# A graph network of four layers on one core: the third layer's messages with loaded one-hot matrices, a product split between GpSimd and VectorE, and tile numbers read behind an add

## The chip, the cores and the metric

The kernel runs on one core of a Trainium2 chip. The metric is the device time of one execution in microseconds (us). The engines of the core are called PE (TensorE, matrix multiplication), DVE (VectorE), ACT (ScalarE), POOL (GpSimd) and SP (SyncE, which here only issues DMAs). Each runs its own list of instructions, and they wait for one another through semaphores.

## The reference

A graph of 1024 nodes with 512 numbers each and 17408 edges goes through four pairs of a message layer and a feed-forward layer. Each message layer gathers a row per edge, weights it, and sums the rows by the node that the edge leads to. What the change touches:

```python
x = x + _L0_gnn_ref(_layernorm(x), L0_gnn_weight, src, dst, edge_weight)
#   h = x @ weight.T ; msgs = edge_weight[:, None] * h[dst] ; out = segment_sum(msgs, src)
...
x = x + _L2_gnn_ref(_layernorm(x), src, dst, edge_attr_20, edge_weight, edge_attr_3, ...)
#   xs, xv = scalar part (128) and vector part (3 x 128) of the node rows, each times a matrix
#   sj, vj = xs[dst], xv[dst];  Yv = Y1 * direction of the edge
#   W = (softplus(f @ Wf1 + bf1) @ Wf2 + bf2) * edge_weight[:, None]      (a filter per edge)
#   o0a = sj*Y0 ; o0b = <vj, Yv> ; ova = sj x Yv ; ovb = vj*Y0             (1 + 1 + 3 + 3 blocks of 128)
#   agg = segment_sum([o0a, o0b, ova, ovb] * W, src)                       (8 x 128 numbers a node)
...
x = x + _L3_gnn_ref(_layernorm(x), src, dst, L3_gnn_W, L3_gnn_b)
```

The second layer and the fourth also sum gathered rows by node, as the first does; they differ in which end of the edge is gathered and in the weight.

## The kernel before, in words

**Chunks and one-hot matrices.** The edges are sorted into 8 tiles of 128 nodes and padded, which gives `CH` = 144 chunks of 128 edges; all edges of a chunk belong to one tile. A chunk is summed by node with a matrix product on PE: a one-hot matrix of 128 edges by 128 nodes (1, or the edge's weight, where the edge leads to the node) against the 128 rows of the edges. The result, in PSUM, is added by DVE to the tile's rows in SBUF. Which tile a chunk belongs to is data, so DVE reads eight tile numbers at a time from SBUF into registers (`tiles_of`, one TENSOR_LOAD) and uses them as an address offset.

**`aggregate`** does this for the first, second and fourth layer (stages l0a, l1a, l3a). For each chunk POOL issues an indirect DMA (a gather) of 128 rows, DVE makes the one-hot (`one_hot`), PE multiplies, and DVE adds (`add`). DVE and PE run loops of 16 chunks (`Fori`), so chunk numbers are register values there.

**`vector_messages`** is the third layer's stage t2, written out without loops. Its order within an engine is the order of the code. For chunk q:

- SP loads, a block of four chunks at a time into a ring of three blocks, the filters and edge records (`fil`, 1040 KB a block). A block is loaded when the block three earlier has been summed.
- POOL issues the gather of chunk q + 6 (`gather`, into a ring of eight), then makes 3 x 128 columns of the messages of chunk q (`vectors`: three vector blocks times one filter block).
- ACT scales the vector blocks by the direction (`products`, one chunk ahead) and, later, one message block by the direction (`scale`).
- DVE runs, in this order: `mix(q)` (two message blocks), the first and the second add of the dot product with `one_hot(q)` between them, `add(q - 2)` (1024 columns out of PSUM), and a last product that is called "outer" here, after the semaphore that it raises.
- PE multiplies the one-hot by the message in two halves of 512 columns.

`vectors(q)` waits for the second add of the dot product (`dotted`), PE waits for `vectors`, `scale` and outer, `mix(q)` waits until PE is done with chunk q - 4, and `gather(q + 6)` until PE is done with chunk q - 2. In the profile the lines are: mix L1869, first add L1891, one-hot L1875, second add L1894, add L1882, outer L1901, gather L1795, vectors L1805, PE L1856 and L1857.

Of the kernel before, what the change touches and what calls it, by code (L numbers as in the profile page):

```python
# [22 lines left out]
P = 128  # L23
# [112 lines left out]
class Shared:  # L136


    def __init__(self, nc, ctx):
        def sb(name, shape, dt=F32):  # L140
            return ctx.enter_context(nc.sbuf_tensor(name, shape, dt))

        def dram(name, shape):
            return nc.dram_tensor(name, shape, F32, kind="Internal").ap()

        self.X = sb("X", [P, NT, D])
        self.XL = sb("XL", [P, NT, D])
# [12 lines left out]
        self.by_dst = dram("by_dst", [SLOTS, RD])  # L160
        self.rows = dram("rows", [4 * N, D])
        self.slot = sb("slot", [P, 2, EP], I32)
# [662 lines left out]
def aggregate(nc, c, tag, order, rec, index, lo, weight, table, total, clear=False, ahead=None, dense=None):  # L825
# [4 lines left out]
    with Stage(nc, tag) as s:  # L830
        at = s.sb("at", [P, CH], I32)
        rows = [s.sb(f"rows{j}", [P, D]) for j in range(DEEP)]
        hot = [s.sb(f"hot{j}", [P, P]) for j in range(DEEP)]
# [4 lines left out]
        loaded = s.sem("loaded")  # L838
        flat = total[:, :, :].rearrange("p t d -> p (t d)")
# [3 lines left out]
        with nc.Block() as block:  # L843
# [23 lines left out]
            @block.vector  # L867
            def _(dve):
                dve.sem_inc(summed, DEEP)
                if clear:  # L870
                    dve.memset(flat, 0.0).then_inc(added, LEAD)
                else:
                    dve.sem_inc(added, LEAD)

                def one_hot(chunk, j):
                    dve.wait_ge(summed, chunk + 1)
                    low = rec[:, bass.ds(chunk, 1), lo:lo + 1].rearrange("p a b -> p (a b)")
                    if weight is None:
                        dve.tensor_scalar(hot[j][:], c.iota[:, 0:P], low, None, ALU.is_equal).then_inc(marked, 1)
                    else:  # L880
                        w = rec[:, bass.ds(chunk, 1), weight:weight + 1].rearrange("p a b -> p (a b)")
                        dve.tensor_scalar(hot[j][:], c.iota[:, 0:P], low, w,
                                          ALU.is_equal, ALU.mult).then_inc(marked, 1)

                def add(chunk, j, tiles):
                    tile = tiles[j % KNOWN]
                    dve.wait_ge(summed, DEEP + chunk + 1)
                    dve.wait_ge(added, LEAD + chunk)
                    there = flat[:, bass.ds(tile * D, D)]
                    dve.tensor_tensor(there, there, part[j % LEAD][:], ALU.add).then_inc(added, 1)  # L890

                for j in range(LEAD):
                    one_hot(j, j)
# [6 lines left out]
                for j in range(DEEP):  # L900
                    chunk = (LOOPS - 1) * DEEP + j
                    if chunk + LEAD < CH:
                        one_hot(chunk + LEAD, (j + LEAD) % DEEP)
                    if j % KNOWN == 0:
                        tiles = tiles_of(nc, c, dve, order, chunk)
                    add(chunk, j, tiles)

            @block.tensor
            def _(pe):
# [9 lines left out]
                def sums(i):  # L919
                    for j in range(DEEP):  # L920
# [4 lines left out]
                        pe.matmul(part[j % LEAD][:], hot[j][:], rows[j][:], start=True, stop=True)\  # L925
# [781 lines left out]
ADD_LAG = 2  # L1707

# [36 lines left out]
def vector_messages(nc, c, a, total, ahead):  # L1745
# [7 lines left out]
    with Stage(nc, "t2") as s:  # L1753
# [3 lines left out]
        hot = [s.sb(f"hot{j}", [P, P]) for j in range(MADE)]  # L1757
# [5 lines left out]
        placed, begun, mixed, marked, halved, dotted, outer, scaled, vectored, summed, added, loaded = (s.sem(n) for n in (  # L1763
            "placed", "begun", "mixed", "marked", "halved", "dotted", "outer", "scaled", "vectored", "summed", "added",
# [10 lines left out]
        def wait_filter(engine, q):  # L1775
            engine.wait_ge(filed[q // QUAD % BLOCKS], 16 * (q // QUAD // BLOCKS + 1))

        with nc.Block() as block:
            @block.sync
            def _(sp):  # L1780
                for b in range(CH // QUAD):
                    if b >= BLOCKS:
                        sp.wait_ge(summed, QUAD * (b - BLOCKS + 1))
                    sp.dma_start(fil[b % BLOCKS][:], table[:, b * QUAD:(b + 1) * QUAD, :])\
                        .then_inc(filed[b % BLOCKS], 16)
# [5 lines left out]
            def _(pool):  # L1791
# [7 lines left out]
                def vectors(q):  # L1799
# [5 lines left out]
                    pool.tensor_tensor(mess[k][:, VB:VB + 3 * P].rearrange("p (a f) -> p a f", a=3),  # L1805
                                       rows[q % RING][:, P:4 * P].rearrange("p (a f) -> p a f", a=3),
                                       filter_of(q)[:, 3 * P:4 * P].unsqueeze(1).to_broadcast([P, 3, P]),
# [39 lines left out]
            def _(pe):  # L1847
                for q in range(CH):
# [3 lines left out]
                    pe.wait_ge(marked, q + 1)  # L1852
# [3 lines left out]
                    pe.matmul(part[k][:, 0:D], hot[k][:], mess[k][:, P:P + D], start=True, stop=True)  # L1856
                    pe.matmul(part[k][:, D:2 * D], hot[k][:], mess[k][:, P + D:P + 2 * D], start=True, stop=True)\  # L1857
# [3 lines left out]
            def _(dve):  # L1861
# [12 lines left out]
                def one_hot(q):  # L1874
                    dve.tensor_scalar(hot[q % MADE][:], c.iota[:, 0:P], c.rec_s[:, q, S_LO:S_LO + 1],  # L1875
                                      c.rec_s[:, q, S_W:S_W + 1], ALU.is_equal, ALU.mult).then_inc(marked, 1)
# [8 lines left out]
                tiles = None  # L1885
                for q in range(CH + ADD_LAG):
                    d = dots[q % MADE]
                    if q < CH:
# [100 lines left out]
def layer0_messages(nc, c, a):  # L1989
# [5 lines left out]
    aggregate(nc, c, "l0a", 0, c.rec_s, S_OTHER, S_LO, S_W, c.rows[0:N, :], c.X)  # L1995
# [188 lines left out]
```

## Time and profile before

| | us |
|---|---|
| runs (3): median, lowest, highest | 2650.22, 2647.7, 2653.13 |
| the profiled execution: time, span | 2649.74, 2648.0 |
| busy in the span: PE, DVE, POOL, ACT | 2085.0, 1742.0, 1562.5, 656.6 |
| stage t2: its first and last mix start at | 1825.0, 2176.5 |
| stage l0a: its first and last gather are issued at | 242.8, 421.9 |

The span is what the trace covers, from the first instruction to the last; all positions in the text are microseconds from its start. A row of the timeline gives start, duration, engine, line, operation, tiles and shapes, and in brackets the idle time before it with what ended it. Busy time alone says little here, since the stages have different limits; each stage is read by itself.

### The profile page before, as it was taken

The numbers are of one execution on the slowest core, as the hardware profiler recorded it, in microseconds if no ns is written. First come the engines' busy times: TensorE is split into PE (matmuls) and PEld (weight loads), VectorE is DVE, ScalarE is ACT, GpSimd is POOL, SyncE is SP. The second block draws the span as 40 slices with busy tenths as digits, with TensorE's granted clock in tenths as the row PEclk, the third lists the DMA queues.
The fourth block names the chain that finished last, engine by engine and source line by source line (L and its number), as shares of the span: only waits on it lengthen the run. The fifth ranks groups of instructions, "written<-read, shape, count | busy, mean of one in ns | idle before, by whom it ended". The sixth has DMA issues, their size and how long they took to land. (4 is left out here: it accounts for less than half of the span.)

```text
span 2648.0 us, 23901 instructions
## 1 busy us (share of the span) xinstructions
PE 2085.0 (79%) x5190; PEld 892.6 (34%) x5190; DVE 1742.0 (66%) x4493; ACT 656.6 (25%) x1801; POOL 1562.5 (59%) x1563
## 2 busy tenths in 40 slices
PE   6986887877887879768999759485878777588975
PEld 3442223333433334334333224233222224233232
DVE  7765774588788887761176741526999992466853
ACT  3540001222222222220000010104777773010000
POOL 5774776677777777766677710004888870047720
PEclk9998999998989899998999979678999998799987
DMA  5556664499999999983277600005666640057711
GB/s 190 210 210 164 210 210 136 159 400 398 406 398 397 398 398 402 402 342 119 78 222 210 202 13 0 17 7 181 212 217 223 216 144 17 0 181 210 210 39 52
DMA packets 184319, 542.87 MB, mean 205 GB/s; under 512 B 47132, under 2 KB 49648, under 8 KB 179392
## 3 DMA queue, kind: packets, MB, share of 16 engines
q0 software_dynamic: 136080, 459.45, 48.9%
q1 hardware_dynamic: 48128, 82.20, 9.5%
q8 instruction: 38, 0.62, 0.1%
q14 instruction: 73, 0.60, 0.1%
HBM read 485.86 MB, written 55.69 MB: 205 GB/s over the span
## 5 line engine op out<-in xcount | busy, mean ns | idle before, releaser
L1563 POOL DMA_INDIRECT m0g_rows<-in_L_ffn_w_rows,m_memory x512 | 510.2, 997 | 167.4 <-issue 108.0
L1513 PE MATMUL m_out<-m0g_rows,m_diag 128*128 128x512 f32 x1024 | 494.3, 634 | 126.4 <-ACT m_diag L1463 126.3
L1657 DVE SCALAR_TENSOR_TENSOR m0g_rows<-XL,m0g_rows 128x512 f32<-128x512 f32 x512 | 336.0, 689 | 92.1 <-DMA m0g_rows<-in_L_ffn_w_rows,m_memory 89.5
L1513 PEld LDWEIGHTS m_out<-m0g_rows,m_diag 128*128 128x128 f32 x1024 | 198.6, 201 | 382.2 <-issue 205.1
L1463 ACT ACTIVATE m_diag<-ident,m_value 128x128 f32<-128x128 f32 x512 | 163.6, 390 | 493.8 <-DVE m_value L1663 493.8
L1856 PE MATMUL t_part<-t_mess,t_hot 128*128 128x512 f32 x288 | 159.4, 635 | 85.8 <-DVE t_mess L1901 68.4
L925 PE MATMUL l0a_part<-l0a_rows,l0a_hot 128*128 128x512 f32 x288 | 154.8, 634 | 48.0 <-DMA l0a_rows<-rows,l0a_at 42.9
L1795 POOL DMA_INDIRECT t_rows<-rows,t_at x144 | 165.2, 1147 | 29.6 <-issue 20.8
L1882 DVE TENSOR_TENSOR tg_total<-tg_total,t_part 128x1024 f32 x144 | 174.3, 1210 | 10.0 <-issue 6.9
L642 POOL DMA_INDIRECT by_dst<-loose_d,slot x136 | 133.2, 979 | 76.7 <-issue 40.2
L339 POOL DMA_INDIRECT by_src<-pre_ring,slot x136 | 133.9, 984 | 59.1 <-issue 39.6
L863 POOL DMA_INDIRECT l3a_rows<-rows,l3a_at x144 | 140.0, 973 | 43.9 <-PE l3a_part L925 27.7
L863 POOL DMA_INDIRECT l1a_rows<-rows,l1a_at x144 | 140.0, 972 | 44.0 <-PE l1a_part L925 25.6
L1836 ACT ACTIVATE t_mess<-t_mess,rec_s 128x128 f32<-128x128 f32 x432 | 142.0, 391 | 83.9 <-DVE t_mess L1869 83.9
L863 POOL DMA_INDIRECT l0a_rows<-rows,l0a_at x144 | 136.5, 948 | 44.0 <-PE l0a_part L925 33.5
L925 PE MATMUL l3a_part<-l3a_rows,l3a_hot 128*128 128x512 f32 x288 | 145.4, 619 | 16.8 <-DMA l3a_rows<-rows,l3a_at 12.2
L1805 POOL TENSOR_TENSOR t_mess<-t_rows,t_fil 128x384 f32<-128x384 f32 x144 | 145.4, 1010 | 21.6 <-DVE t_dots L1894 19.3
L925 PE MATMUL l1a_part<-l1a_rows,l1a_hot 128*128 128x512 f32 x288 | 143.3, 617 | 16.7 <-DMA l1a_rows<-rows,l1a_at 10.9
L1857 PE MATMUL t_part<-t_mess,t_hot 128*128 128x512 f32 x288 | 148.1, 596 | 0.0
L1827 ACT ACTIVATE t_dots<-t_rows,rec_s 128x128 f32<-128x128 f32 x432 | 139.8, 386 | 12.7 <-DMA t_rows<-rows,t_at 12.7
L420 PE MATMUL pre_fps<-pre_wf,pre_hid 128*128 128x512 f32 x272 | 127.3, 612 | 18.7 <-DVE pre_ring L576 18.1
L890 DVE TENSOR_TENSOR l3g_agg<-l3g_agg,l3a_part 128x512 f32 x144 | 99.1, 688 | 46.2 <-PE l3a_part L925 43.8
(394 smaller groups left out, 3067.0 us busy)
## 6 DMA issues: line engine op xcount, KB each, us to landing
t_fil<-by_src SPq DMA_DIRECT2D x36, 1040.0 KB, 5.8
m0g_rows<-in_L_ffn_w_rows,m_memory POOLq DMA_INDIRECT x512, 6.3
rows<-l1t_row SPq DMA_DIRECT2D x32, 256.0 KB, 2.0
l1w_w<-in_L_gnn_W_rel SPq DMA_DIRECT2D x4, 1024.0 KB, 9.7
l1h_w<-in_L_gnn_W_ffn SPq DMA_DIRECT2D x2, 2048.0 KB, 7.3
l0a_rows<-rows,l0a_at POOLq DMA_INDIRECT x144, 3.6
l1a_rows<-rows,l1a_at POOLq DMA_INDIRECT x144, 3.7
t_rows<-rows,t_at POOLq DMA_INDIRECT x144, 4.0
```

The lines of the kernel that those rows point to most:

```text
L863: pool.indirect_dma_start(rows[q % DEEP][:], None, table, bass.IndirectOffsetOnAxis(ap=at[:, q:q + 1], axis=0))\
L925: pe.matmul(part[j % LEAD][:], hot[j][:], rows[j][:], start=True, stop=True)\
L1463: act.mul(diag[slot][:], c.ident[:], value[slot // PART][:, k:k + 1]).then_inc(spread, 1)
L1513: pe.matmul(out[u][:], diag[slot][:], rows[:, slot, D:2 * D], start=h == 0 and k == 0, stop=h == HEADS - 1 and k == TOPK - 1).then_inc(use ...
L1563: pool.indirect_dma_start(rows[:, slot, :], None, a["L0_ffn_w_rows"], bass.IndirectOffsetOnAxis(ap=memory[T % 2][:, h * TOPK + k:h * TOPK ...
L1657: last = dve.scalar_tensor_tensor(out=rows[:, first + k, 0:D], in0=c.XL[:, T, :], scalar=1.0, in1=rows[:, first + k, 0:D], op0=ALU.mult, o ...
L1795: pool.indirect_dma_start(rows[q % RING][:], None, c.rows[0:N, :], bass.IndirectOffsetOnAxis(ap=at[:, q:q + 1], axis=0))\
L1805: pool.tensor_tensor(mess[k][:, VB:VB + 3 * P].rearrange("p (a f) -> p a f", a=3), rows[q % RING][:, P:4 * P].rearrange("p (a f) -> p a f" ...
L1836: last = act.mul(mess[k][:, VA + d * P:VA + (d + 1) * P], mess[k][:, Q:Q + P], c.rec_s[:, q, S_U + d:S_U + d + 1])
L1856: pe.matmul(part[k][:, 0:D], hot[k][:], mess[k][:, P:P + D], start=True, stop=True)
L1857: pe.matmul(part[k][:, D:2 * D], hot[k][:], mess[k][:, P + D:P + 2 * D], start=True, stop=True)\
L1882: dve.tensor_tensor(there, there, part[q % MADE][:], ALU.add).then_inc(added, 1)
```

## The change

Three things change.

1. The first layer's stage l0a writes each of its 144 weighted one-hot matrices to a table `hots` in device memory: every four chunks SP issues a store of 256 KB, and DVE, before it overwrites a one-hot, waits until that one has been stored. The third layer sums by the same node with the same weight, so stage t2 loads the matrices instead of making them: SP issues a second DMA of 256 KB with each filter block, the block's semaphore counts both, and DVE's `one_hot` is gone from t2. PE waits for the block where it waited for the one-hot.
2. In `vectors`, POOL makes 3 x 104 of the 3 x 128 columns (`OWN` = 104); DVE makes the other 3 x 24 (`rest`), where the one-hot was.
3. In t2 the read of the next eight tile numbers stands behind `add` instead of ahead of it, and the first read stands ahead of the loop. In `aggregate` DVE's loop is written out, so its chunk numbers are constants, and the tile numbers are read ahead of the one-hot of every eighth chunk throughout.

```diff
-def aggregate(nc, c, tag, ..., clear=False, ahead=None, dense=None):
+def aggregate(nc, c, tag, ..., clear=False, ahead=None, dense=None, keep=None):
...
+            if keep is not None:
+                @block.sync
+                def _(sp):
+                    for b in range(CH // QUAD):
+                        j = b % (DEEP // QUAD)
+                        sp.wait_ge(marked, QUAD * (b + 1))
+                        sp.dma_start(keep[:, b * QUAD:(b + 1) * QUAD, :], hots[:, j * QUAD:(j + 1) * QUAD, :])\
+                            .then_inc(kept[j], 16)
+                    for sem in kept:
+                        sp.wait_ge(sem, 16 * (CH // DEEP))
...
-                with dve.Fori(0, LOOPS - 1) as i:
-                    for j in range(DEEP):
-                        if j % KNOWN == 0:
-                            tiles = tiles_of(nc, c, dve, order, i * DEEP + j)
-                        one_hot(i * DEEP + j + LEAD, (j + LEAD) % DEEP)
-                        add(i * DEEP + j, j, tiles)
...
+                for chunk in range(CH):
+                    if chunk % KNOWN == 0:
+                        tiles = tiles_of(nc, c, dve, order, chunk)
                     if chunk + LEAD < CH:
-                        one_hot(chunk + LEAD, (j + LEAD) % DEEP)
...
+                        one_hot(chunk + LEAD)
+                    add(chunk, tiles)
...
 def vector_messages(nc, c, a, total, ahead):
...
         def wait_filter(engine, q):
-            engine.wait_ge(filed[q // QUAD % BLOCKS], 16 * (q // QUAD // BLOCKS + 1))
+            engine.wait_ge(filed[q // QUAD % BLOCKS], 32 * (q // QUAD // BLOCKS + 1))
...
                     sp.dma_start(fil[b % BLOCKS][:], table[:, b * QUAD:(b + 1) * QUAD, :])\
                         .then_inc(filed[b % BLOCKS], 16)
+                    sp.dma_start(hot[b % BLOCKS][:], c.hots[:, b * QUAD:(b + 1) * QUAD, :])\
+                        .then_inc(filed[b % BLOCKS], 16)
...
-                    pool.tensor_tensor(mess[k][:, VB:VB + 3 * P].rearrange("p (a f) -> p a f", a=3),
...
+                    pool.tensor_tensor(mess[k][:, VB:VB + 3 * P].rearrange("p (a f) -> p a f", a=3)[:, :, 0:OWN],
...
-                    pe.wait_ge(marked, q + 1)
+                    wait_filter(pe, q)
...
-                        one_hot(q)
+                        rest(q)
                         dve.wait_ge(halved, q + 1)
                         dve.tensor_tensor(d[:, 0, :], d[:, 0, :], d[:, 2, :], ALU.add).then_inc(dotted, 1)
                     if q >= ADD_LAG:
-                        if (q - ADD_LAG) % KNOWN == 0:
-                            tiles = tiles_of(nc, c, dve, 0, q - ADD_LAG)
                         add(q - ADD_LAG, tiles)
+                        after = q - ADD_LAG + 1
+                        if after % KNOWN == 0 and after < CH:
+                            tiles = tiles_of(nc, c, dve, 0, after)
...
-    aggregate(nc, c, "l0a", 0, c.rec_s, S_OTHER, S_LO, S_W, c.rows[0:N, :], c.X)
+    aggregate(nc, c, "l0a", 0, c.rec_s, S_OTHER, S_LO, S_W, c.rows[0:N, :], c.X, keep=c.hots)
```

DVE in stage t2, at a chunk where tile numbers are read (TENSOR_LOAD is the read, ISA a wait, L1882 the add; lines are those of before):

```order
1180 L1869 TENSOR_TENSOR t_mess<-t_fil,t_rows 128x256
1181 L1891 TENSOR_TENSOR t_dots<-t_dots 128x128
1182 L1875 TENSOR_SCALAR t_hot<-iota,rec_s 128x128
1183 L1894 TENSOR_TENSOR t_dots<-t_dots 128x128
1184 L819 TENSOR_LOAD tile_row
1185 L1882 ISA
1186 L1882 TENSOR_TENSOR tg_total<-tg_total,t_part 128x1024
1187 L1901 TENSOR_TENSOR t_mess<-t_dots,t_fil 128x128
```

The same engine and place in the changed kernel (its own line numbers: mix L1881, first add L1906, rest L1888, second add L1909, add L1897, outer L1917):

```order
1758 L1881 TENSOR_TENSOR t_mess<-t_fil,t_rows 128x256
1759 L1906 TENSOR_TENSOR t_dots<-t_dots 128x128
1760 L1888 TENSOR_TENSOR t_mess<-t_rows,t_fil 128x3x24
1761 L1909 TENSOR_TENSOR t_dots<-t_dots 128x128
1762 L1897 ISA
1763 L1897 TENSOR_TENSOR tg_total<-tg_total,t_part 128x1024
1764 L820 TENSOR_LOAD tile_row
1765 L1917 TENSOR_TENSOR t_mess<-t_dots,t_fil 128x128
```

The one-hot's place is taken by a product of 3 x 24 columns, and the read has moved from between second add and add to between add and outer.

DVE in the fourth layer's stage l3a, in the loop of before, around the read of the second eight tile numbers (L890 is the add, L879 the one-hot, REGISTER_ALU computes an address):

```order
2253 L890 TENSOR_TENSOR l3g_agg<-l3g_agg,l3a_part 128x512
2254 L819 ISA
2255 L819 TENSOR_LOAD tile_row
2256 L876 REGISTER_ALU
2257 L879 ISA
2258 L879 TENSOR_SCALAR l3a_hot<-iota,rec_d 128x128
```

There the read stood behind an add already, with three more instructions of the sequencer between it and the next operation; in the changed kernel add, read and one-hot follow each other directly.

## Rows read from the trace of the kernel before

**Rows 1.** Windows, l0a then t2: busy us (count) by engine, PE clock, DMA share, GB/s.
```profile
340.00:390.00 50.00, 42.83 (x82) 12.14 (x80) 39.96 (x82) 0.00 (x0) 37.82 (x41) 1.00 0.68 210
1950.00:2000.00 50.00, 40.03 (x83) 13.75 (x81) 48.84 (x121) 38.20 (x125) 44.19 (x42) 1.00 0.65 220
```

**Rows 2.** Timeline of stage t2, DVE and POOL, one chunk.
```profile
1958.79 0.41 DVE L1869 TENSOR_TENSOR t_mess<-t_fil,t_rows 128x256 f32<-128x256 f32 x1
1958.86 1.19 POOL L1795 DMA_INDIRECT t_rows<-rows,t_at  x1 [0.16 <-issue]
...
1959.12 0.28 DVE L1891 TENSOR_TENSOR t_dots<-t_dots 128x128 f32<-128x128 f32 x1
...
1959.32 0.34 DVE L1875 TENSOR_SCALAR t_hot<-iota,rec_s 128x128 f32<-128x128 f32 x1
...
1959.58 0.28 DVE L1894 TENSOR_TENSOR t_dots<-t_dots 128x128 f32<-128x128 f32 x1
1959.78 1.21 DVE L1882 TENSOR_TENSOR tg_total<-tg_total,t_part 128x1024 f32 x1
...
1960.06 1.02 POOL L1805 TENSOR_TENSOR t_mess<-t_rows,t_fil 128x384 f32<-128x384 f32 x1
...
1960.91 0.33 DVE L1901 TENSOR_TENSOR t_mess<-t_dots,t_fil 128x128 f32<-128x128 f32 x1
1961.16 0.41 DVE L1869 TENSOR_TENSOR t_mess<-t_fil,t_rows 128x256 f32<-128x256 f32 x1
```

**Rows 3.** Timeline of t2 where POOL was late once: gather, outer, vectors.
```profile
2089.66 0.98 POOL L1795 DMA_INDIRECT t_rows<-rows,t_at  x1 [2.17 <-DVE t_dots L1894]
2090.14 1.68 DVE L1901 TENSOR_TENSOR t_mess<-t_dots,t_fil 128x128 f32<-128x128 f32 x1
2090.66 1.00 POOL L1805 TENSOR_TENSOR t_mess<-t_rows,t_fil 128x384 f32<-128x384 f32 x1
```

**Rows 4.** Timeline of t2 around a read of tile numbers, DVE and POOL.
```profile
1988.80 0.28 DVE L1894 TENSOR_TENSOR t_dots<-t_dots 128x128 f32<-128x128 f32 x1
1989.49 1.22 DVE L1882 TENSOR_TENSOR tg_total<-tg_total,t_part 128x1024 f32 x1 [0.41 <-issue]
...
1990.46 0.98 POOL L1795 DMA_INDIRECT t_rows<-rows,t_at  x1 [0.16 <-issue]
...
1991.62 0.28 DVE L1894 TENSOR_TENSOR t_dots<-t_dots 128x128 f32<-128x128 f32 x1
...
1993.95 0.28 DVE L1894 TENSOR_TENSOR t_dots<-t_dots 128x128 f32<-128x128 f32 x1
```

**Rows 5.** Waits in stage t2 (us in total, times, longest): those reads.
```profile
DVE tg_total L1882 <- issue: 6.9, 17, 0.4
```

**Rows 6.** Products on POOL, 384 and 512 columns: ns min/median/max, first and last start.
```profile
L1805 POOL TENSOR_TENSOR t_mess<-t_rows,t_fil x144: 996/1008/1024, 1826.7 to 2177.7; 128x384 f32<-128x384 f32 x144
L1240 POOL TENSOR_TENSOR l3g_own<-l3g_own,l3g_bias x8: 1260/1443/1451, 2532.1 to 2541.6; 128x512 f32<-128x512 f32 x8
```

**Rows 7.** Timeline of stage l3a, DVE, a read of tile numbers behind an add.
```profile
2419.27 0.69 DVE L890 TENSOR_TENSOR l3g_agg<-l3g_agg,l3a_part 128x512 f32 x1 [0.16 <-issue]
2420.22 0.29 DVE L879 TENSOR_SCALAR l3a_hot<-iota,rec_d 128x128 f32<-128x128 f32 x1 [0.27 <-issue]
```

**Rows 8.** All second adds of t2: ns min/median/max, first and last start.
```profile
L1894 DVE TENSOR_TENSOR t_dots<-t_dots x144: 275/278/288, 1826.3 to 2177.3; 128x128 f32<-128x128 f32 x144
```

**Rows 9.** Start of t2: DVE's memset and first mix, and the first three filter loads (KB, us to landing).
```profile
1818.23 6.88 DVE L1884 MEMSET tg_total<- 128x8192 f32 x1 [18.56 <-issue]
...
1825.03 0.36 DVE L1869 TENSOR_TENSOR t_mess<-t_fil,t_rows 128x256 f32<-128x256 f32 x1
...
t_fil<-by_src SPq DMA_DIRECT2D x3, 1040.0 KB, 9.5
```

**Rows 10.** Gathers of l0a (ns, first and last start), and the page's stores of 256 KB.
```profile
L863 POOL DMA_INDIRECT l0a_rows<-rows,l0a_at x144: 942/946/1091, 242.8 to 421.9; - x144
...
rows<-l1t_row SPq DMA_DIRECT2D x32, 256.0 KB, 2.0
```

More of the change, by code:

```diff
@@ L161, in __init__ @@
         self.rows = dram("rows", [4 * N, D])
+        self.hots = dram("hots", [P, CH, P])
         self.slot = sb("slot", [P, 2, EP], I32)
@@ L822, in tiles_of, with aggregate @@
     return tiles
-def aggregate(nc, c, tag, order, rec, index, lo, weight, table, total, clear=False, ahead=None, dense=None):
+def aggregate(nc, c, tag, order, rec, index, lo, weight, table, total, clear=False, ahead=None, dense=None, keep=None):
     with Stage(nc, tag) as s:
@@ L832, in aggregate @@
         rows = [s.sb(f"rows{j}", [P, D]) for j in range(DEEP)]
-        hot = [s.sb(f"hot{j}", [P, P]) for j in range(DEEP)]
+        hots = s.sb("hots", [P, DEEP, P])
+        hot = [hots[:, j, :] for j in range(DEEP)]
         part = [s.ps(f"part{j}") for j in range(LEAD)]
@@ L838, in aggregate @@
         loaded = s.sem("loaded")
+        kept = [s.sem(f"kept{b}") for b in range(DEEP // QUAD)] if keep is not None else []
         flat = total[:, :, :].rearrange("p t d -> p (t d)")
@@ L873, in _, with one_hot @@
                     dve.sem_inc(added, LEAD)
-                def one_hot(chunk, j):
+                def one_hot(chunk):
+                    j = chunk % DEEP
                     dve.wait_ge(summed, chunk + 1)
-                    low = rec[:, bass.ds(chunk, 1), lo:lo + 1].rearrange("p a b -> p (a b)")
+                    if keep is not None and chunk >= DEEP:
+                        dve.wait_ge(kept[chunk // QUAD % (DEEP // QUAD)], 16 * (chunk // DEEP))
+                    low = rec[:, chunk, lo:lo + 1]
@@ L883, in one_hot, with add @@
                                           ALU.is_equal, ALU.mult).then_inc(marked, 1)
-                def add(chunk, j, tiles):
-                    tile = tiles[j % KNOWN]
+                def add(chunk, tiles):
                     dve.wait_ge(summed, DEEP + chunk + 1)
                     dve.wait_ge(added, LEAD + chunk)
-                    there = flat[:, bass.ds(tile * D, D)]
-                    dve.tensor_tensor(there, there, part[j % LEAD][:], ALU.add).then_inc(added, 1)
+                    there = flat[:, bass.ds(tiles[chunk % KNOWN] * D, D)]
+                    dve.tensor_tensor(there, there, part[chunk % LEAD][:], ALU.add).then_inc(added, 1)
@@ L924, in sums @@
                         pe.wait_ge(landed[j][0], landed[j][1] + (i + 1) * 16)
-                        pe.matmul(part[j % LEAD][:], hot[j][:], rows[j][:], start=True, stop=True)\
+                        pe.matmul(part[j % LEAD][:], hot[j], rows[j][:], start=True, stop=True)\
                             .then_inc(summed, 1)
@@ L1707 @@
 ADD_LAG = 2
+OWN = 104
 def vector_node_rows(nc, c, w):
@@ L1756, in vector_messages @@
         rows = [s.sb(f"rows{j}", [P, D]) for j in range(RING)]
-        hot = [s.sb(f"hot{j}", [P, P]) for j in range(MADE)]
+        hot = [s.sb(f"hot{b}", [P, QUAD, P]) for b in range(BLOCKS)]
         dots = [s.sb(f"dots{j}", [P, 3, P]) for j in range(MADE)]
@@ L1762, in vector_messages @@
         filed = [s.sem(f"filed{b}") for b in range(BLOCKS)]
-        placed, begun, mixed, marked, halved, dotted, outer, scaled, vectored, summed, added, loaded = (s.sem(n) for n in (
-            "placed", "begun", "mixed", "marked", "halved", "dotted", "outer", "scaled", "vectored", "summed", "added",
+        placed, begun, mixed, halved, dotted, outer, scaled, vectored, summed, added, loaded = (s.sem(n) for n in (
+            "placed", "begun", "mixed", "halved", "dotted", "outer", "scaled", "vectored", "summed", "added",
             "loaded"))
@@ L1855, in _ @@
                     pe.wait_ge(outer, q + 1)
-                    pe.matmul(part[k][:, 0:D], hot[k][:], mess[k][:, P:P + D], start=True, stop=True)
-                    pe.matmul(part[k][:, D:2 * D], hot[k][:], mess[k][:, P + D:P + 2 * D], start=True, stop=True)\
+                    pe.matmul(part[k][:, 0:D], hot[q // QUAD % BLOCKS][:, q % QUAD, :], mess[k][:, P:P + D], start=True, stop=True)
+                    pe.matmul(part[k][:, D:2 * D], hot[q // QUAD % BLOCKS][:, q % QUAD, :], mess[k][:, P + D:P + 2 * D], start=True, stop=True)\
                         .then_inc(summed, 1)
@@ L1872, in mix, with rest @@
                                       ALU.mult).then_inc(mixed, 1)
[L1874 to L1876 removed]
+                def rest(q):
+                    dve.tensor_tensor(mess[q % MADE][:, VB:VB + 3 * P].rearrange("p (a f) -> p a f", a=3)[:, :, OWN:P],
+                                      rows[q % RING][:, P:4 * P].rearrange("p (a f) -> p a f", a=3)[:, :, OWN:P],
+                                      filter_of(q)[:, 3 * P + OWN:4 * P].unsqueeze(1).to_broadcast([P, 3, P - OWN]),
+                                      ALU.mult)
                 def add(q, tiles):
```

18 lines of the change are left out of this document (6 added, 12 removed).

## The prediction

> **What bounds the kernel now.** I read the windows first, to see which engine is full in the two stages that the change works in [rows 1]. In the third layer's stage t2, DVE is busy 48.84 of 50 us and POOL 44.19, PE and ACT about 40 and 38, and the DMA engines are at 0.65. In l0a nothing is full: POOL is the densest apart from PE, and it issues gathers at an even beat, 144 of them from 242.8 to 421.9, one per 1.252 us [rows 10], while each takes 0.946. So l0a goes at the pace at which POOL issues, and the same loop runs in l1a and l3a. DVE's work there can change without the stage's time changing.
>
> Then the timeline of one chunk of t2 [rows 2]. From one mix to the next it takes 2.37 (elsewhere 2.38; I take 2.38), and DVE never waits. But it is not DVE's work alone that fills the 2.38. Where POOL lags behind DVE, after a read of tile numbers, two second adds are 1991.62 and 1993.95 apart, 2.33 [rows 4]. In the usual chunk two things lengthen each other.
>
> First, outer takes 0.33, where products of the same 128 columns take 0.28, and it ends 0.16 after `vectors` has ended (1960.06 + 1.02 = 1961.08, outer's end 1961.24) [rows 2]. This is no accident: in the chunk where POOL came late, outer began at 2090.14 and lasted 1.68, until 2091.82, and `vectors` ended at 2091.66, again 0.16 before [rows 3]. So outer, with two operands in SBUF, waits while POOL multiplies. Add, with one operand in PSUM, runs beside it undisturbed.
>
> Second, a gather that starts just behind a mix takes 1.19 instead of 0.98 [rows 2, 4]: it ends at 1960.05, 0.85 after mix ended (1959.20). A gather that starts clear of mix takes 0.98 [rows 4].
>
> That closes a ring of two engines: `vectors` ends, 0.16 later outer ends, 0.33 later the mix behind it ends, 0.85 later the gather ends, 0.01 later `vectors` starts and takes 1.02. The sum is 2.37, the chunk. DVE alone would need 2.33, POOL alone 1.02 + 0.16 + 0.98 = 2.16. **The ring binds, DVE is right behind it.**
>
> **The change, part by part.**
>
> *POOL's product.* 384 columns take at least 0.996, 512 at least 1.260 [rows 6], so a column costs 2.06 ns and 72 fewer save 0.148. In proportion to the columns it would be 0.19; if only the fixed part counted, 0. I take 0.148, since two rows of the same operation give it. The ring goes from 2.38 to 2.23. The Trainium skill, in "GPSIMD Engine Reference", section "Elementwise — side-by-side cycle accounting", gives about 2.6 cycles an element at 1.2 GHz for a product of two tensors, which as an estimate is 0.156 for 72 columns; the sum by it would be 1 us lower.
>
> *One-hot out, rest in.* On DVE the one-hot holds back the next operation by 0.26 (1959.32 to 1959.58), a product of 256 columns by 0.33 and one of 128 by 0.20 [rows 2]: 1 ns a column and about 0.07. For 72 columns that is 0.145. The bounds are 0.07 (no fixed part) and 0.20 (the 128-column row). DVE alone goes from 2.33 to 2.33 - 0.26 + 0.145 = 2.215, between 2.14 and 2.27. So the ring (2.23) still binds, narrowly, and DVE's bounds are its floor. Rest has no semaphore of its own; outer behind it raises the one for which PE waits, and it waits for rows and filter that mix has waited for.
>
> *The price of a chunk* is the larger of the two, 2.23, so 0.148 less. It holds where a gather is in the way: 144 chunks less the first 3 (filling) and the last 6 (no gather left), 135 x 0.148 = 20.0. The last 6 run at DVE's own pace: 6 x 0.115 = 0.7. As a check, 135 chunks at 2.38, 6 at 2.33 and the reads below make 342; the second adds run from 1826.3 to 2177.3, 351.0 [rows 8], and the 9 between are those first 3, the filling, which I leave as it is.
>
> *Tile numbers behind the add.* The read costs 0.41 of idle time 17 times [rows 5]. Around one, second adds lie 2.82 and 2.33 apart instead of 2 x 2.38, so a read costs 0.39 net [rows 4]. From the start of the operation ahead of it to the start of the one behind, it takes 0.69 (1988.80 to 1989.49). In l3a, where it stands behind an add already, it takes 0.95 from that add's start, with three more instructions between, and 0.27 from its end [rows 7]. If the read began when the operation ahead had ended, the longer list could not take less (0.27 against 0.41); if it begins beside that operation, 0.69 and 0.95 fit. So I take it to run beside the add, whose place is 1.13 long (1959.78 to 1960.91) [rows 2], and to cost nothing: 17 x 0.39 = 6.6 gained. The cover is the add; without it the read costs up to 0.39 again.
>
> *Loads of one-hots.* Each block gets a second DMA of 256 KB behind one of 1040 KB. A block is asked for when the block three earlier is summed, some 8 chunks before mix needs it, 17 us, against 9.5 for the three loads at the start together [rows 9]; in the steady state it hides. At 0.65 of the DMA engines [rows 1], with 580 KB a chunk instead of 516 in 2.23 instead of 2.38, the share becomes 0.65 x 1.124 x 1.067 = 0.78. At the start mix now waits for filter and one-hots of block 0; it began as DVE's memset ended (1825.1) [rows 9], so some of the quarter more of bytes may show: between 0 and 2.4 (a quarter of 9.5), and I take 0.5.
>
> *Stores in l0a.* 36 x 256 KB beside gathers of 256 KB a chunk, a quarter more, brings the DMA share there from 0.68 to 0.85. POOL's beat stays; the last gathers may land later, 0 to 1 us, I take 0.4. DVE's added wait is for stores some 13 chunks old, 16 us against a landing of 2.0 [rows 10]. The last store goes out with the last one-hot, four chunks (5 us) ahead of the last add, so SP's wait for it is hidden.
>
> *DVE's loop written out* in three stages: 0, covered by POOL's beat.
>
> PE is busy 40.03 of 50 us, 1.91 a chunk of 2.38, at the full clock [rows 1]; that is under 2.23 and stays hidden, with 0.32 left for its waits.
>
> **Sum:** 2649.7 - 20.0 - 0.7 - 6.6 + 0.5 + 0.4 = 2623.3 for the profiled execution, which lies 0.5 under the median of the runs. So 2624 us, 1.0% faster. About 0.2%, 5 us, is what a measurement of this kernel can tell from no change.
>
> **Rivals.**
>
> *A. The read is not hidden:* it begins when the add has ended and delays outer by 0.27 to 0.41. The two row pairs speak against it, but they are two. 17 x 0.39 = 6.6 are not gained: 2630.
>
> *B. The ring doesn't shorten:* POOL's time is set by something other than columns, or the gather grows by what the product loses. Then only the reads are gained: 2643. Against it: the 512-column row is longer than the 384-column one.
>
> *C. Stores clog l0a.* If a store of 256 KB fills all DMA engines for its whole 2.0 us [rows 10], a chunk needs 0.68 x 1.252 + 2.0/4 = 1.35 and the gathers, not POOL, set the beat: 144 x 0.10 = 14 back, 2638. More likely those 2.0 are mostly latency.
>
> *D. Slower: rest closes the gap through which the gather slips.* Before, mix and first add (both with two SBUF operands) were followed by the one-hot, with one; now rest makes it four such operations in a row, until second add ends. If the gather got in only behind the last of them, it would be let go 0.54 later than behind mix (0.33 + 0.20 + 0.145 + 0.28 against 0.41), and the ring would be 2.23 + 0.54 = 2.77: 135 x 0.39 = 53 lost, 2649.7 + 53 - 7 = 2696. It decides from a delay of 0.20 a chunk on. Against it: first add begins 0.33 after mix, before mix ends, and still the gather ended 0.85 after mix, in the time that it needs [rows 2]; it seems to get in between two operations.
> The Trainium skill, in "SBUF — State Buffer", section "Who interferes with whom", states the rule: VectorE's second port is GpSimd's too, an instruction with two SBUF inputs contends with a GpSimd one that reads SBUF, and the later one is blocked in full. The outer that waits for `vectors` [rows 3] agrees; whether it holds for a gather against a row of products no page says, and D is what it would do at worst.
>
> *E. More than forecast:* the product shrinks in proportion (0.19), rest costs near its lower bound, and the chunk is 2.17: 135 x 0.21 + 7 = 35 gained, 2615.
>
> **How the numbers follow.** Forecast (chunk 2.21 to 2.25, 2618 to 2629) 0.60, A 0.14, B 0.08, C 0.05, D 0.06, E 0.07. From 2610 to 2638 lie all but B, D and an edge of C: 0.86 at most, and I keep it so wide because the ring's parts come from few rows. Forecast, A, C, E and half of B are faster by over 0.2%: 0.90. The other half of B is within 0.2%: 0.04. D is slower: 0.06.
>
> **What would show it.** In the changed kernel's t2: second adds 2.21 to 2.25 apart; `vectors` at 0.84 to 0.87; outer at 0.28 to 0.31; rest at 0.21 to 0.24; gather still near 1.2; no idle time of DVE behind the reads (outer 1.13 behind the add there as well). In l0a gathers still 1.25 apart. I am wrong if the gather grows (D), if outer begins 1.4 or more behind an add at every eighth chunk (A), if `vectors` stays near 1.0 (B), or if gathers of l0a spread (C).

## The result and the profile after

The changed kernel takes 2622.01 us (median of 5 runs, 2615.81 to 2624.73) beside 2650.22 (2647.7 to 2653.13): a ratio of 0.989, 95% interval 0.9877 to 0.9904. The forecast was 2624. The profiled execution is the fastest of the five (2615.81, span 2614.1); some 8 us of its lead lie between the end of l0a and the start of t2, nearly all of it in stages that the change doesn't touch (l1a, which it does, is 0.1 shorter), so I compare stages and not spans.

Windows of the changed kernel, the stretches of [rows 1] (l0a, then t2; the columns are those of before):

```profile
340.00:390.00 50.00, 39.34 (x83) 13.85 (x82) 37.82 (x83) 0.00 (x0) 37.81 (x41) 1.00 0.83 265
1950.00:2000.00 50.00, 43.60 (x91) 15.29 (x91) 50.00 (x137) 41.49 (x135) 42.45 (x45) 1.00 0.80 276
```

The DMA share rises from 0.68 to 0.83 in l0a and from 0.65 to 0.80 in t2 (0.85 and 0.78 were forecast). DVE is now busy all of t2's 50 us, where it had 48.84: the idle times at the reads are gone.

Each line's instructions in the changed kernel (ns min/median/max, first and last start): second add, `vectors`, rest, outer, the gathers of t2 and of l0a. They answer to [rows 8], [rows 6], [rows 2] and [rows 10].

```profile
L1909 DVE TENSOR_TENSOR t_dots<-t_dots x144: 274/278/284, 1819.7 to 2143.2; 128x128 f32<-128x128 f32 x144
L1817 POOL TENSOR_TENSOR t_mess<-t_rows,t_fil x144: 845/855/869, 1820.2 to 2143.7; 128x312 f32<-128x312 f32 x144
L1888 DVE TENSOR_TENSOR t_mess<-t_rows,t_fil x144: 217/220/226, 1819.6 to 2143.1; 128x72 f32<-128x72 f32 x144
L1917 DVE TENSOR_TENSOR t_mess<-t_dots,t_fil x144: 275/290/1004, 1820.1 to 2144.5; 128x128 f32<-128x128 f32 x144
L1807 POOL DMA_INDIRECT t_rows<-rows,t_at x144: 946/1042/1187, 1810.8 to 2129.4; - x144
L877 POOL DMA_INDIRECT l0a_rows<-rows,l0a_at x144: 942/946/1088, 242.7 to 421.8; - x144
```

The second adds now span 323.5 us, where they spanned 351.0. The terms of the forecast that lie in that stretch give 351.0 - 20.0 - 0.7 - 6.6 = 323.7. The gathers of l0a keep their beat.

One chunk of t2 in the changed kernel, DVE and POOL in the timeline (it answers to [rows 2]):

```profile
1961.31 0.41 DVE L1881 TENSOR_TENSOR t_mess<-t_fil,t_rows 128x256 f32<-128x256 f32 x1
...
1961.54 1.04 POOL L1807 DMA_INDIRECT t_rows<-rows,t_at  x1 [0.32 <-PE t_part L1869]
1961.65 0.28 DVE L1906 TENSOR_TENSOR t_dots<-t_dots 128x128 f32<-128x128 f32 x1
...
1961.85 0.22 DVE L1888 TENSOR_TENSOR t_mess<-t_rows,t_fil 128x72 f32<-128x72 f32 x1
1961.99 0.28 DVE L1909 TENSOR_TENSOR t_dots<-t_dots 128x128 f32<-128x128 f32 x1
...
1962.19 1.21 DVE L1897 TENSOR_TENSOR tg_total<-tg_total,t_part 128x1024 f32 x1
...
1962.60 0.86 POOL L1817 TENSOR_TENSOR t_mess<-t_rows,t_fil 128x312 f32<-128x312 f32 x1
...
1963.33 0.29 DVE L1917 TENSOR_TENSOR t_mess<-t_dots,t_fil 128x128 f32<-128x128 f32 x1
1963.54 0.41 DVE L1881 TENSOR_TENSOR t_mess<-t_fil,t_rows 128x256 f32<-128x256 f32 x1
...
1963.76 1.05 POOL L1807 DMA_INDIRECT t_rows<-rows,t_at  x1 [0.30 <-PE t_part L1869]
```

From mix to mix it is 2.23. The ring can be read off: `vectors` ends at 1963.46, outer at 1963.62 (0.16 later), mix at 1963.95 (0.33), the gather at 1964.81 (0.86). New is the bracket of the gather: it used to follow `vectors` at once and now waits for PE, begins 0.23 behind mix's start instead of 0.07, and takes 1.04 instead of 1.19. Its end still lies 0.86 behind mix's, so the wait for PE costs nothing here.

Waits of DVE and POOL in t2 of the changed kernel (us in total, times, longest):

```profile
DVE tg_total L1897 <- PE t_part L1869: 3.2, 3, 1.6
...
POOL t_rows L1807 <- PE t_part L1869: 44.2, 131, 2.6
```

The 6.9 us of the reads [rows 5] have no line any more.

### The profile page after: what moved, and what is told of

Same layout as the page of the kernel before. It is cut to its first block and busy times, and to the rows that moved or that the text cites. A ratio compares the mean times of both kernels' runs of the same rounds, so it can differ in the third digit from the quotient of the medians.

```text
span 2614.1 us, 22812 instructions
## 1 busy us (share of the span) xinstructions
PE 2071.5 (79%) x5190; PEld 897.9 (34%) x5190; DVE 1714.3 (66%) x4492; ACT 656.6 (25%) x1801; POOL 1521.2 (58%) x1563
## 5 line engine op out<-in xcount | busy, mean ns | idle before, releaser
L934 PE MATMUL l0a_part<-l0a_rows,l0a_hots 128*128 128x512 f32 x288 | 146.1, 634 | 58.7 <-DMA l0a_rows<-rows,l0a_at 48.0
L1807 POOL DMA_INDIRECT t_rows<-rows,t_at x144 | 149.6, 1039 | 49.3 <-PE t_part L1869 44.2
L1897 DVE TENSOR_TENSOR tg_total<-tg_total,t_part 128x1024 f32 x144 | 173.8, 1207 | 3.2 <-PE t_part L1869 3.2
L934 PE MATMUL l3a_part<-l3a_rows,l3a_hots 128*128 128x512 f32 x288 | 143.0, 614 | 17.7 <-DMA l3a_rows<-rows,l3a_at 12.9
L934 PE MATMUL l1a_part<-l1a_rows,l1a_hots 128*128 128x512 f32 x288 | 143.2, 615 | 16.7 <-DMA l1a_rows<-rows,l1a_at 11.7
L905 DVE TENSOR_TENSOR X<-X,l0a_part 128x512 f32 x144 | 99.0, 687 | 50.7 <-PE l0a_part L934 49.3
```

Of the source, the lines that this page charges most:

```text
L905: dve.tensor_tensor(there, there, part[chunk % LEAD][:], ALU.add).then_inc(added, 1)
L934: pe.matmul(part[j % LEAD][:], hot[j], rows[j][:], start=True, stop=True)\
L1807: pool.indirect_dma_start(rows[q % RING][:], None, c.rows[0:N, :], bass.IndirectOffsetOnAxis(ap=at[:, q:q + 1], axis=0))\
L1897: dve.tensor_tensor(there, there, part[q % MADE][:], ALU.add).then_inc(added, 1)
```

## The experiments

Ratios are to the kernel before on the same chip. Its median lay between 2648.35 and 2651.61 on the chips used, so the times of runs from different chips compare to some 3 us only. "Second adds" are the first and last start of that line, whose distance is the length of the stage.

**The parts apart.** *The read of tile numbers alone*, in the kernel before:

```diff
-                tiles = None
+                tiles = tiles_of(nc, c, dve, 0, 0)
...
                     if q >= ADD_LAG:
-                        if (q - ADD_LAG) % KNOWN == 0:
-                            tiles = tiles_of(nc, c, dve, 0, q - ADD_LAG)
                         add(q - ADD_LAG, tiles)
+                        after = q - ADD_LAG + 1
+                        if after % KNOWN == 0 and after < CH:
+                            tiles = tiles_of(nc, c, dve, 0, after)
```

> The kernel before with one part of the change alone: in t2 the tile numbers are read behind the add. If the read runs beside the add, the 17 idle times of 0.41 ahead of an add vanish, the spacing of second adds is 2.38 throughout, and 17 x 0.39 = 6.6 us are gained: 2643.6. If the read begins only when the add has ended (rival A), outer begins 1.4 or more behind every eighth add and the time stays at 2650.

2642.31 us, 0.9978 (0.9967 to 0.9989): 5.8 us gained, 2.9 to 8.7. The second adds of this kernel:

```profile
L1894 DVE TENSOR_TENSOR t_dots<-t_dots x144: 273/277/285, 1827.2 to 2172.1; 128x128 f32<-128x128 f32 x144
```

344.9 instead of 351.0, 6.1 less. So the read runs beside the add, and rival A, by which nothing is gained, is refuted.

*DVE's loop of `aggregate` written out*, without the store:

```diff
-                with dve.Fori(0, LOOPS - 1) as i:
-                    for j in range(DEEP):
...
+                for chunk in range(CH):
```

> The kernel before with DVE's loop in the three summing stages written out, and nothing stored. If POOL's issue sets the pace there, nothing changes: 2650, gathers still 1.252 apart in l0a. Rival: the summing stages were held up by DVE's registers and branches at times, and 1 to 4 us are gained.

2646.32 us, 0.9998 (0.9988 to 1.0009): no change that shows. The gathers of l0a still go from 242.6 to 421.7, 179.1 as before.

*The same with the stores of l0a's one-hots*, t2 as before:

```diff
-    aggregate(nc, c, "l0a", 0, c.rec_s, S_OTHER, S_LO, S_W, c.rows[0:N, :], c.X)
+    aggregate(nc, c, "l0a", 0, c.rec_s, S_OTHER, S_LO, S_W, c.rows[0:N, :], c.X, keep=c.hots)
```

> As the kernel with the loop written out, and in l0a the one-hots are stored, but t2 still makes its own: the price of the stores alone. Forecast of the prediction: 0.4 us, at most 1, more than with the loop written out; the changed kernel's trace, where the last add of l0a starts 1.7 us later than before, says 1.7. Rival C (stores fill the DMA engines): 14 us more.

2647.85 us, 0.9995 (0.9984 to 1.0005): the stores cost nothing that can be measured; rival C is refuted.

*The changed kernel with all of the product on POOL*: DVE has lost its one-hot and got nothing for it.

```diff
-OWN = 104
+OWN = 128
...
-                        rest(q)
```

> The changed kernel, but POOL makes all 3 x 128 columns and DVE no rest, so that DVE has 0.145 less work a chunk than in the changed kernel and POOL 0.148 more. If the ring of vectors, outer, mix and gather binds, a chunk is 1.02 + 0.16 + 0.33 + 0.85 + 0.01 = 2.37, DVE waits 0.3 a chunk inside outer (about 0.6 long), and the time is 2622 + 135 x 0.14 = 2641. Rival: DVE's work alone bound the chunk before and POOL only followed; then a chunk is 2.07 to 2.2 (POOL alone 2.16) and the time 2600 to 2618.

2639.97 us, 0.997 (0.9961 to 0.998): 2.3 us under the kernel with the reads alone. DVE alone needs at most 2.20 a chunk now (the last five, which have no gather beside them) where it needed 2.33, and the chunk stays 2.38. That is 0.13 less and not the one-hot's 0.26, since second add now waits for first add's result: it stands 0.31 behind it, where it stood 0.46. This kernel's timeline, DVE and POOL:

```profile
1958.87 1.01 POOL L1817 TENSOR_TENSOR t_mess<-t_rows,t_fil 128x384 f32<-128x384 f32 x1
1959.57 0.47 DVE L1916 TENSOR_TENSOR t_mess<-t_dots,t_fil 128x128 f32<-128x128 f32 x1
1959.96 0.41 DVE L1881 TENSOR_TENSOR t_mess<-t_fil,t_rows 128x256 f32<-128x256 f32 x1
1960.04 1.19 POOL L1807 DMA_INDIRECT t_rows<-rows,t_at  x1 [0.16 <-issue]
1961.25 1.01 POOL L1817 TENSOR_TENSOR t_mess<-t_rows,t_fil 128x384 f32<-128x384 f32 x1
1961.95 0.47 DVE L1916 TENSOR_TENSOR t_mess<-t_dots,t_fil 128x128 f32<-128x128 f32 x1
```

What DVE saves comes back as outer's wait: 0.47 instead of 0.33 (about 0.6 was expected), ended 0.16 behind `vectors` (1959.88, 1960.04). That is the ring, shown by taking away the other candidate. Nearly all of the gain beyond the reads comes from shortening POOL's product.

**The width of POOL's product.** *112 columns on POOL, 16 on DVE:*

```diff
-OWN = 104
+OWN = 112
```

> The changed kernel with 112 of each 128 columns in POOL's product and 16 in rest. Theory of the ring of two engines: 24 columns more on POOL cost 24 x 2.06 ns = 0.05 a chunk, vectors 0.90 to 0.91, the chunk goes from 2.225 to 2.275, DVE alone would need about 2.18 and doesn't bind. 135 x 0.05 = 6.7 us more than the changed kernel: about 2629, 0.992 of the kernel before. Rival, DVE binds in the changed kernel already (its busy time is 50.00 of 50): 24 columns less of rest save 0.024 a chunk, 3 us, so 2619.

2629.99 us, 0.9919 (0.9905 to 0.9932): 8 us above the changed kernel, 7 forecast; chunks of 2.28, `vectors` 0.91. Second adds of this kernel:

```profile
L1909 DVE TENSOR_TENSOR t_dots<-t_dots x144: 280/283/291, 1829.9 to 2159.2; 128x128 f32<-128x128 f32 x144
```

329.3 instead of 323.5, though DVE has less to do. The ring sets the pace, not DVE.

*96 columns on POOL, 32 on DVE:*

```diff
-OWN = 104
+OWN = 96
```

> The changed kernel with 96 of each 128 columns in POOL's product and 32 in rest. Theory: the ring shortens by 0.05 to 2.18, while rest grows by 24 columns, 0.024, and DVE alone needs 2.215 + 0.024 = 2.24, so DVE binds now and the chunk is 2.23 to 2.25: 0 to 3 us more than the changed kernel, 2622 to 2625; outer shrinks to 0.28 and begins behind the end of vectors. Rival, the ring alone binds with room in DVE: 6.7 us less than the changed kernel, 2615.

**Both theories were wrong.** 2654.03 us, 1.0009 (1.0 to 1.0018): all of the gain is gone. Two chunks of this kernel's timeline, DVE and POOL:

```profile
1956.95 0.41 DVE L1881 TENSOR_TENSOR t_mess<-t_fil,t_rows 128x256 f32<-128x256 f32 x1
1957.16 1.63 POOL L1807 DMA_INDIRECT t_rows<-rows,t_at  x1 [0.36 <-PE t_part L1869]
1957.29 0.28 DVE L1906 TENSOR_TENSOR t_dots<-t_dots 128x128 f32<-128x128 f32 x1
1957.49 0.24 DVE L1888 TENSOR_TENSOR t_mess<-t_rows,t_fil 128x96 f32<-128x96 f32 x1
1957.66 0.28 DVE L1909 TENSOR_TENSOR t_dots<-t_dots 128x128 f32<-128x128 f32 x1
1958.81 0.80 POOL L1817 TENSOR_TENSOR t_mess<-t_rows,t_fil 128x288 f32<-128x288 f32 x1
1958.99 0.79 DVE L1917 TENSOR_TENSOR t_mess<-t_dots,t_fil 128x128 f32<-128x128 f32 x1
1959.70 0.41 DVE L1881 TENSOR_TENSOR t_mess<-t_fil,t_rows 128x256 f32<-128x256 f32 x1
1959.77 1.19 POOL L1807 DMA_INDIRECT t_rows<-rows,t_at  x1 [0.16 <-issue]
...
1961.74 0.28 DVE L1917 TENSOR_TENSOR t_mess<-t_dots,t_fil 128x128 f32<-128x128 f32 x1
```

The first gather begins while mix runs, as in the changed kernel, but it ends at 1958.79: 1.43 behind mix's end and 0.85 behind the end of second add (1957.94). I call such a gather missed: it got in only behind the last of four products in a row (mix, first add, rest, second add). `vectors` is late, outer waits 0.5 for it, and the chunk takes 2.74 instead of 2.24. The next gather starts at the end of this late outer and gets in behind mix; then `vectors` is in time, outer isn't held up, and the gather after that is missed again, so about every second one is. This is rival D as the prediction has it, at 0.50 a missed gather (0.54 there). Counted over all rows of the timeline, 61 of 144 gathers are missed: 61 x 0.5 = 30 of the 32 us. In the kernel before and in the changed one the count is 0.

**Why a gather is missed.** *12 row buffers in the changed kernel*, so that gathers need not wait for PE:

```diff
-RING = 8
+RING = 12
```

> The changed kernel with 12 row buffers for gathers in place of 8, so that a gather of the third layer no longer waits for TensorE's product of the chunk that last used its buffer. Theory: that wait (gathers start 0.46 ahead of the second add instead of 0.72) is hidden, since the gather ends 0.85 behind mix in either case; gathers go back to 1.19 long and the time is that of the changed kernel within 2 us, 2620 to 2624. Rival, the wait for TensorE is part of what sets the chunk: 0.05 to 0.26 a chunk less for POOL, as far as DVE alone lets it (2.215): 1 to 2 us less, which could not be told apart by time, but then gathers would end earlier than 0.85 behind mix.

2620.52 us, 0.988 (0.9865 to 0.9895): within the interval of the changed kernel, 0 missed. In more than half of the chunks gathers now begin during outer and end 0.86 behind it, as in these rows of this kernel's timeline; the second adds stand below them:

```profile
1955.45 0.29 DVE L1917 TENSOR_TENSOR t_mess<-t_dots,t_fil 128x128 f32<-128x128 f32 x1
1955.58 1.02 POOL L1807 DMA_INDIRECT t_rows<-rows,t_at  x1
...
L1909 DVE TENSOR_TENSOR t_dots<-t_dots x144: 274/290/301, 1825.9 to 2148.2; 128x128 f32<-128x128 f32 x144
```

POOL runs ahead, outer is not held up (0.29), and the chunk is still 2.22 (322.3 in all beside 323.5): what DVE needs alone, forecast as 2.215.

*96 columns and 12 row buffers:*

```diff
-RING = 8
+RING = 12
...
-OWN = 104
+OWN = 96
```

> The changed kernel with 96 columns in POOL's product (as the run that took 2654) and 12 row buffers, so that gathers don't wait for TensorE. In the run with 96 columns and 8 buffers, 60 of 144 gathers began 0.21 behind mix's start, let go by TensorE, and ended 0.85 behind second add; those that began 0.07 to 0.08 behind it ended 0.85 behind mix. Theory: it is the late start, by the wait for TensorE, that lets a gather miss mix's end. With 12 buffers none is missed, and DVE binds at 2.24 a chunk: 2620 to 2626, 0.990 of the kernel before. Rival: rest of 96 columns closes the way in whatever the gather's start, and the time stays near 2650.

2650.86 us, 1.0007 (0.9998 to 1.0016). The theory of the late start falls. Rows of this kernel's timeline:

```profile
1955.66 0.41 DVE L1881 TENSOR_TENSOR t_mess<-t_fil,t_rows 128x256 f32<-128x256 f32 x1
1955.68 1.82 POOL L1807 DMA_INDIRECT t_rows<-rows,t_at  x1 [0.16 <-PE t_part L1869]
...
1956.36 0.28 DVE L1909 TENSOR_TENSOR t_dots<-t_dots 128x128 f32<-128x128 f32 x1
```

A gather that begins 0.02 behind mix's start, where those missed with 8 buffers began 0.21 behind it, is missed too (63 in all), and again ends 0.86 behind second add. Those that begin 0.07 or 0.08 behind it, right at the end of an outer that `vectors` had held up, are never missed: 62 of 62 get in here, 60 of 60 with 96 columns and 8 buffers.

*96 columns, with rest moved ahead of first add.* Second add needs first add's result. In each run without misses so far that has rest between the two or nothing, it stood 0.31 to 0.35 behind first add, and 0.31 is what it takes with nothing between (in the kernel before, the one-hot with its one operand stood there). With 96 columns of rest it is 0.37. So perhaps DVE's short wait for that result is the gap that a gather needs.

```diff
-OWN = 104
+OWN = 96
...
                         mix(q)
+                        rest(q)
                         dve.wait_ge(begun, q + 1)
                         dve.tensor_tensor(d[:, 0, :], d[:, 0, :], d[:, 1, :], ALU.add).then_inc(halved, 1)
-                        rest(q)
                         dve.wait_ge(halved, q + 1)
```

> As the kernel with 96 columns in POOL's product and 8 row buffers (2654 us, 60 gathers missed mix's end), with rest moved ahead of first add, so that second add stands right behind first add and has to wait for its result: 0.32 from first add to second add, 0.12 more of DVE in a chunk, as in the kernel without rest. Theory: a gather misses because rest of 96 columns fills the time in which DVE would wait for first add's result, and DVE's row of products has no gap left; with the gap back no gather is missed (none ends 1.4 behind mix) and DVE binds at 2.24 + 0.12 = 2.36 a chunk: about 2622 + 16 = 2640. Rival: what counts is the work of rest itself in the row; gathers go on being missed, 60 x 0.5 = 30 us more, about 2670.

2638.3 us, 0.9962 (0.9948 to 0.9976), no gather missed. This kernel's timeline:

```profile
1953.76 0.42 DVE L1881 TENSOR_TENSOR t_mess<-t_fil,t_rows 128x256 f32<-128x256 f32 x1
1953.85 1.19 POOL L1807 DMA_INDIRECT t_rows<-rows,t_at  x1 [0.36 <-PE t_part L1869]
1954.10 0.25 DVE L1888 TENSOR_TENSOR t_mess<-t_rows,t_fil 128x96 f32<-128x96 f32 x1
1954.26 0.29 DVE L1907 TENSOR_TENSOR t_dots<-t_dots 128x128 f32<-128x128 f32 x1
1954.59 0.29 DVE L1909 TENSOR_TENSOR t_dots<-t_dots 128x128 f32<-128x128 f32 x1
```

The gap is back (1954.26 to 1954.59, 0.33) and the same four products let every gather in. The forecast holds, but it isn't proof: gathers now begin 0.09 behind mix's start, near the place from which none was missed before either. And the rows speak against the theory itself: second add stands 0.321, 0.346 and 0.371 (medians) behind first add with 48, 72 and 96 columns of rest, 0.025 more for each 24 columns. So second add shows no wait for first add's result at 72 columns either, and yet no gather of the changed kernel is missed.

**Toward a faster one.** *First add ahead of mix, 12 row buffers*, so that a gather has only 0.20 to wait for behind outer; and *the same with 120 columns on POOL*:

```diff
-RING = 8
+RING = 12
...
-                        mix(q)
                         dve.wait_ge(begun, q + 1)
                         dve.tensor_tensor(d[:, 0, :], d[:, 0, :], d[:, 1, :], ALU.add).then_inc(halved, 1)
+                        mix(q)
                         rest(q)
```

> The changed kernel with 12 row buffers and first add ahead of mix, so that behind outer stands an operation of 0.20 in place of one of 0.33. Theory: a gather gets in at the end of the operation that runs when it asks, so it ends 0.85 behind first add, 0.13 earlier than now. The ring would be 0.85 + 0.16 + 0.20 + 0.85 + 0.01 = 2.07, DVE alone binds at 2.215 or, since the wait of second add for first add is now covered by mix, a little under: 2616 to 2622. Rival: only mix's end lets it in (it is the long operation, not the first, that gives the gap); then the ring is 0.85 + 0.16 + 0.53 + 0.85 + 0.01 = 2.40 and the time about 2645.

2634.21 us, 0.995 (0.9936 to 0.9963), between theory and rival. Gathers do end 0.85 behind first add, 34 of them, but 33 are missed, as this one in this kernel's timeline:

```profile
1960.38 0.29 DVE L1917 TENSOR_TENSOR t_mess<-t_dots,t_fil 128x128 f32<-128x128 f32 x1
1960.50 1.90 POOL L1807 DMA_INDIRECT t_rows<-rows,t_at  x1
...
1961.26 0.29 DVE L1909 TENSOR_TENSOR t_dots<-t_dots 128x128 f32<-128x128 f32 x1
```

It ends at 1962.40, 0.85 behind second add (1961.55), with five products in a row and first add's result long there. Of the gathers that begin at this place, 0.27 to 0.30 ahead of mix, 34 got in at outer's end and 32 didn't; the 32 that begin a little later, 0.25 ahead of mix, took 0.98 and weren't held up at all.

> As the kernel with first add ahead of mix and 12 row buffers, and 120 columns in POOL's product, 8 in rest. Theory: vectors 0.94, the ring 0.94 + 0.16 + 0.20 + 0.85 + 0.01 = 2.16, DVE alone 2.215 less 48 columns at 1 ns = 2.167, so the chunk is 2.17 and the time 0.055 x 135 = 7 us under the changed kernel, 2613 to 2616. Rival, only mix's end lets the gather in: the ring is 2.49, 36 us over the changed kernel, about 2658.

2617.13 us, 0.9877 (0.9862 to 0.9893), the lowest of all, with 2 gathers missed. The theory, 2613 to 2616 with chunks of 2.17, was a little too good: the chunk is 2.19 and `vectors` 0.96, not 0.94; the rival's 2658 is refuted. Here 127 gathers begin at the end of an outer that was held up, and all of them get in. Second adds of this kernel:

```profile
L1909 DVE TENSOR_TENSOR t_dots<-t_dots x144: 276/280/289, 1828.8 to 2147.6; 128x128 f32<-128x128 f32 x144
```

318.8 instead of 323.5. In whole runs its interval overlaps that of the changed kernel, so it isn't shown to be faster.

**The loads.** *One-hots loaded for three blocks only:*

```diff
...
-                    sp.dma_start(hot[b % BLOCKS][:], c.hots[:, b * QUAD:(b + 1) * QUAD, :])\
-                        .then_inc(filed[b % BLOCKS], 16)
+                    if b < BLOCKS:
+                        sp.dma_start(hot[b % BLOCKS][:], c.hots[:, b * QUAD:(b + 1) * QUAD, :])\
+                            .then_inc(filed[b % BLOCKS], 16)
```

> The changed kernel, but the stored one-hots are loaded for the first three blocks only, and the later blocks use those again (33 of the 36 loads and the right one-hots for them are left out). Theory: the loads are hidden behind some 17 us of lead, so the time is that of the changed kernel within 1 us, 2622; the late start of the stage, 1.1 us, stays, since the first three loads stay. Rival, the loads hold back gathers (256 KB a chunk beside 64 KB): landing of the gathers shorter and the chunk 2.22 down to 2.18, 5 us less.

2619.57 us, 0.9883 (0.9868 to 0.9898), and second adds from 1822.4 to 2146.2, 323.8: the stage is as long as with all loads (323.5). They are hidden, at a DMA share of 0.80 in the changed kernel.

## Why the prediction was right, point by point

- **The ring binds, DVE is right behind it.** Shown: freeing DVE alone gave 2 us, and 24 columns more on POOL cost 8.
- **POOL's product, -0.148 a chunk.** It went from 1.008 to 0.855, 0.153, and the chunk from 2.38 to 2.23. The estimate by the Trainium skill, "GPSIMD Engine Reference", section "Elementwise — side-by-side cycle accounting", was 0.156; the trace agrees with it as well as with the row.
- **Rest at 0.145.** First add to second add is now 0.34 to 0.35, 0.20 of it first add's own. The run with 12 row buffers shows DVE alone at 2.22, and the last six chunks of the changed kernel, which have no gather beside them, run at 2.21 to 2.22. So the ring binds in the changed kernel by about 0.01 a chunk.
- **The reads, 6.6 hidden.** 5.8 in the time (2.9 to 8.7), 6.1 in the stage; A is refuted.
- **Gather "still near 1.2".** Wrong: 1.04. The prediction had PE "hidden, with 0.32 left for its waits" and forgot that POOL waits for PE too, for a row buffer to come free. It cost nothing, since mix's end comes later.
- **Start of t2, +0.5 for the one-hots' loads.** The first mix stands 1.0 later behind DVE's last operation of the stage ahead, but not for the loads: it begins 6.80 behind the start of DVE's memset in both kernels ([rows 9] and, in the changed kernel, the rows below). It is the memset that is issued 1.0 later, and over the runs here its idle time goes from 17.8 to 19.7, with the loads and without. So the term is 0, and the 1.0 lies within that spread.

```profile
1811.82 6.88 DVE L1899 MEMSET tg_total<- 128x8192 f32 x1 [19.57 <-issue]
1818.62 0.36 DVE L1881 TENSOR_TENSOR t_mess<-t_fil,t_rows 128x256 f32<-128x256 f32 x1
```

- **l0a, +0.4.** The last add moved from 428.4 to 430.1, but it stood at 429.3 in the kernel with l0a unchanged, and at 428.8 in one with all stores, so that move is spread. The run with the stores shows no cost that can be told from 0; neither does the written-out loop. One reading of the prediction is wrong here: in l0a POOL is not "the densest apart from PE", DVE is denser (39.96 of 50 us, POOL 37.82) [rows 1]. Nothing came of it, since the gathers kept their beat.
- **Rival B** (POOL's time doesn't follow columns) is refuted by the product's row. **Rival D** was given 6 in 100 on the ground that a gather "seems to get in between two operations". That holds at 72 columns of rest and not at 96: the mechanism is real, and the change stands one step of 24 columns away from it. The prediction had no number for where it begins, so that 72 columns kept clear of it is luck. **Rival E** is refuted by the chunk, 2.23 where it had 2.17.

## What to carry to other kernels

Two engines that hold each other up in turn make a ring, and here its length, not either engine's busy time, was the pace: look for ends that follow the other engine's end at a constant distance, and shorten a part of the ring. Moving work from POOL to DVE paid at 72 columns and cost the whole gain at 96, where POOL's gathers began to miss; try the width in steps and look at the gather's longest durations, since what lies one step on can cost everything. A register read behind a long operation that doesn't need it was free here; ahead of it, it showed 0.41 of idle time each time.

## What the runs showed of the hardware

- A gather issued by POOL while DVE multiplies two operands from SBUF is held up. At times it ends 0.85 behind the end of the product that runs (behind mix for 132 of the changed kernel's 144), at times 0.85 behind the last of four or five (1.6 to 2.0 long instead of 0.94 to 0.98), with gathers begun at the same place going either way (11 of 71 in time with 96 columns, 34 of 66 with first add ahead). Gathers begun just as a held-up outer ended always got in: 60, 62, 34 and 127 in the four runs that have misses, which fits that the run with 120 columns and first add ahead, where nearly all begin so, has only 2. For the others, what decides stays open: neither the start behind mix nor a gap in DVE's row accounts for it.
- The Trainium skill, in "SBUF — State Buffer", section "Who interferes with whom", says that a DVE instruction with two SBUF inputs contends with a GpSimd one that reads SBUF, one blocking the other in full; outer behind `vectors` agrees. It also infers that such a product leaves descriptor generation alone, since that needs the write interface; the prediction, which says that no page speaks of it, overlooked this. The gathers above waited for such products all the same. That doesn't refute the inference: a gather also reads its row numbers (t_at) from SBUF, and no run here tells which of the two was held up.
